# First attention layer: the value projection moved from the first gap to the gap of the turned inputs, sharing its turn of the PSUM bank

### Which function is being tuned?

```python
x = x + layernorm(attn(layernorm(x)))      # first layer, x: (16, 256, 128)
# attn(x):
qkv = einsum('bld,ed->ble', x, w_qkv) + b_qkv          # q, k, v: (16, 256, 16 heads, 8)
p = softmax(einsum('blhc,bmhc->bhlm', q, k) / sqrt(128))
heads = einsum('bhlm,bmhc->blhc', p, v).reshape(16, 256, 128)
return einsum('bld,ed->ble', heads, w_o) + b_o + x
# then: second layer with attention (4 heads) and top-1 experts
```

### What was edited?

The values of batch i are projected in group 1, behind the attention product and the turned inputs, and nothing but scores is left in group 0. For iterations 2 to 13 the turned inputs of batch i+2 and the values of batch i take one turn of `misc` together: the inputs go to its first half, the values to its second, `full` is raised once, behind the values, and `free` once, when ScalarE has copied both. In iterations 14 and 15 there are no inputs to turn and the values have a turn of their own. ScalarE's copies move to group 1 likewise.

```diff
         for i in range(LAST + 2):
-            for what, b in (("v", i), ("xT", i + 2), ("q", i + 2), ("k", i + 2), ("out", i - 1)):
+            for what, b in (("xT", i + 2), ("v", i), ("q", i + 2), ("k", i + 2), ("out", i - 1)):
                 if 0 <= b <= LAST and (what, b) not in turns:
                     turn(what, b)
+                if what == "v" and 2 <= i and i + 2 <= LAST:
+                    turns[("v", i)] = turns[("xT", i + 2)]
...
+        def shares(b):
+            return 4 <= b <= LAST
...
             def prep_x(b):
...
-                last.then_inc(S["full"], 1)
+                if not shares(b):
+                    last.then_inc(S["full"], 1)
...
             def prep_v(b):
                 begin("v", b)
-                token_major(xnT[:, b % 2, :], 0)
+                token_major(xnT[:, b % 2, :], 0, int(shares(b + 2)))
...
-                    if g == 0 and i >= 2 and here:
-                        prep_v(i)
                     if g == 1 and done:
                         attend(i - 1, 3)
                     if g == 1 and fits(i, 2):
                         prep_x(i + 2)
+                    if g == 1 and i >= 2 and here:
+                        prep_v(i)
...
             def turned_x(b):
...
-                A.activation(xnT[:, b % 2, :], misc[:, 0:L1], ACT.Copy).then_inc(S["free"], 1)
+                last = A.activation(xnT[:, b % 2, :], misc[:, 0:L1], ACT.Copy)
+                if shares(b):
+                    last.then_inc(S["xnT_ok"], 1)
+                else:
+                    last.then_inc(S["free"], 1)
...
             def values_in(b):
                 ready("v", b)
                 act.wait_ge(S["av_done"], count(4 * (b - SLOTS + 1)))
+                lo = L1 if shares(b + 2) else 0
+                if shares(b + 2):
+                    act.wait_ge(S["xnT_ok"], b + 2 - 3)
                 A.activation(v32[:, b % SLOTS, :, :, 0:C1],
-                             misc[:, 0:2 * P].rearrange("p (a h c) -> p a h c", a=2, c=C1),
+                             misc[:, lo:lo + L1].rearrange("p (a h c) -> p a h c", a=2, c=C1),
                              ACT.Copy).then_inc(S["free"], 1)
...
-                    if g == 0 and i >= 2 and here:
-                        values_in(i)
                     if g == 1 and fits(i, 2):
                         turned_x(i + 2)
+                    if g == 1 and i >= 2 and here:
+                        values_in(i)
```

More of the change, by code:

```diff
@@ L89, in first_layer @@
                  "full", "free", "q_ok", "k_ok", "km_ok", "v_ok", "v_zero", "a_full", "a_free",
-                 "turned", "norm_ok", "heads_ok", "onT_ok", "mrow0", "mrow1", "b_full", "b_free", "av_done", "o_ev", "rden_ok", "x1_ok", "stored",
+                 "turned", "norm_ok", "heads_ok", "onT_ok", "xnT_ok", "mrow0", "mrow1", "b_full", "b_free", "av_done", "o_ev", "rden_ok", "x1_ok", "stored",
                  "part_ok", "bias_ok"]
@@ L106, in turn @@
         def turn(*name):
-            turns[name] = len(turns)
+            turns[name] = len(set(turns.values()))
         turn("w")
@@ L186, in prep_qk, with token_major @@
                     made.then_inc(S["full"], 1)
-            def token_major(lhs, k):
-                for c in range(2):
-                    last = T.matmul(misc[:, c * P:(c + 1) * P], lhs[:, c * P:(c + 1) * P], wvo[:, k, :],
+            def token_major(lhs, k, half=0):
+                for c in range(2 * half, 2 * half + 2):
+                    last = T.matmul(misc[:, c * P:(c + 1) * P], lhs[:, c % 2 * P:(c % 2 + 1) * P], wvo[:, k, :],
                                     start=True, stop=True)
```

### Where does the old version spend its time?

How to read it: one execution, slowest core, us unless ns; L and a number is a source line. 1 busy time by engine, 2 the same in 40 slices (tenths; PEclk the granted TensorE clock), 3 DMA queues, 4 the chain that set the end, 5 groups by cost and what they waited for, 6 DMA issues and landing times. The chain is left out here.

```text
span 647.5 us, 16117 instructions
## 1 busy us (share of the span) xinstructions
PE 530.5 (82%) x5228; PEld 398.6 (62%) x5228; DVE 454.8 (70%) x1285; ACT 373.4 (58%) x989; POOL 327.1 (51%) x543
## 2 busy tenths in 40 slices
PE   2899999999999999999917888887766229999920
PEld 2576666666665566666506777776655229999920
DVE  2265789888888888888534888886786605788870
ACT  1215676676676576676604988866772015677750
POOL 5141134444456555421245367767888710377776
PEclk9999999999999999999956999979995559999975
DMA  4200523110000010010110000000000222234333
GB/s 107 72 2 2 164 68 53 23 23 17 19 15 9 18 20 19 19 19 19 36 32 32 2 1 2 2 3 9 17 23 29 73 60 67 45 49 63 35 33 33
DMA packets 38100, 21.63 MB, mean 33 GB/s; under 512 B 13433, under 2 KB 36353, under 8 KB 38018
## 3 DMA queue, kind: packets, MB, share of 16 engines
q1 hardware_dynamic: 18544, 10.65, 7.2%
q0 software_dynamic: 6640, 4.92, 5.4%
q10 hardware_dynamic: 12834, 5.04, 3.1%
HBM read 10.11 MB, written 8.12 MB: 28 GB/s over the span
## 5 line engine op out<-in xcount | busy, mean ns | idle before, releaser
L331 DVE TENSOR_REDUCE nmax<-psA 128x2 f32<-128x512 f32 x256 | 164.9, 686 | 62.3 <-PE psA L209 61.7
L493 ACT ACTIVATE pr<-psB 128x512 f32<-128x512 f32 x250 | 136.0, 595 | 93.7 <-PE psB L226 93.6
L209 PE MATMUL psA<-km,qp 24*128 24x256 f32 x768 | 127.9, 429 | 2.2 <-DVE nmax L331 1.7
L226 PE MATMUL psB<-q,km 26*128 26x256 f32 (+1 forms) x752 | 111.6, 413 | 0.4 <-DMA q<-mT 0.4
L209 PEld LDWEIGHTS psA<-km,qp 24*128 24x128 f32 x768 | 80.9, 199 | 34.7 <-DVE nmax L331 23.2
L1602 POOL DMA_INDIRECT out<-wz,ys x39 | 63.5, 1628 | 54.4 <-ACT wz L1557 45.6
L586 POOL TENSOR_TENSOR km<-kraw,rows_of 128x768 f32<-128x768 f32 x16 | 23.5, 1468 | 120.6 <-ACT kraw L468 113.0
L226 PEld LDWEIGHTS psB<-q,km 26*128 26x128 f32 (+1 forms) x752 | 69.7, 190 | 1.5 <-DMA q<-mT 0.8
L240 PE MATMUL psO<-pr,v 128*32 128x256 f32 x1024 | 69.3, 389 | 0.1
L1165 ACT ACTIVATE prob<-psS,nbias 128x128 f32<-128x128 f32 x128 | 45.6, 381 | 12.5 <-DVE nbias L984 12.4
L1458 DVE TENSOR_TENSOR hT<-psH,e_nb1T 128x512 f32<-128x512 f32 x39 | 27.0, 692 | 31.7 <-PE psH L1419 23.8
(11 more groups left out here) (198 smaller groups left out, 1173.6 us busy)
## 6 DMA issues: line engine op xcount, KB each, us to landing
q<-mT SPq DMA_DIRECT2D x256, 1.0 KB
ys<-y_sorted SPq DMA_DIRECT2D x39, 72.0 KB, 1.9
e_w<-W ACTq DMA_DIRECT2D x1, 2048.0 KB
e_w<-W ACTq DMA_DIRECT2D x4, 512.0 KB
xs<-x_all SPq DMA_DIRECT2D x16, 128.0 KB
out<-x_all SPq DMA_DIRECT2D x15, 128.0 KB, 3.7
x_all<-x SPq DMA_DIRECT2D x1, 1536.0 KB, 9.0
out<-wz,ys POOLq DMA_INDIRECT x39
```

The source lines that it names most:

```text
L209: last = T.matmul(psA[:, (16 * b + n) % 3, c * L1:(c + 1) * L1], query_part(b, h, depth, c), keys(b, h, depth, slice(0, L1)), start=True, ...
L226: last = T.matmul(bank_of(b, h)[:, c * L1:(c + 1) * L1], keys(b, h, depth, slice(c * P, (c + 1) * P)), queries(b, h, depth, slice(0, L1)), ...
L331: V.tensor_reduce(nmax[:, b % 2, hf, :, at], psA[:, (16 * b + n) % 3, :].rearrange("p (c m) -> p c m", c=2), AX.X, ALU.max, negate=True).t ...
L493: A.activation(pr[:, h % PRING, :, :].rearrange("p c l -> p (c l)"), bank_of(b, h), ACT.Exp, scale=SCALE1).then_inc(S["b_free"], 1)
```

### How fast was the old version?

| | |
|---|---|
| time, median of 3 (lowest to highest) | 648.04 us (647.04 to 653.3) |
| profiled execution: its time, its span | 649.26 us, 647.5 us |
| busy share of the span: PE, DVE, ACT, POOL | 82%, 70%, 58%, 51% |
| 215 to 255 us (40 us): PE, DVE, ACT busy | 39.14, 34.46, 26.66 us |
| 255 to 295 us (40 us): PE, DVE, ACT busy | 39.95, 33.16, 28.52 us |
| reductions of the maxima (L331), mean of one, of 256 | 686 ns |
| value projections (L191, 4 instructions a batch), median of one | 275 ns |
| granted TensorE clock, 215 to 255 and 255 to 295 us | 1.00, 1.00 |

### What was predicted before the run?

TensorE was taken to set the pace of the first layer's loop, busy 39 to 40 of every 40 us. Twelve iterations at 0.45 us plus 0.6 us for iteration 14 made 6 us: 648 + 6 = 654 us, range 647 to 657.5.

### Did it help?

The kernel now needs 1.2% more time.

The changed kernel takes 658.02 us (median of four runs, 656.06 to 659.18); the kernel before, run beside it and counted with its earlier runs, takes 649.25 us. The ratio is 1.0125, with an interval of 1.0064 to 1.0185: slower by 8.1 us, give or take 3.9. The profiled execution took 658.99 us, its span is 657.2 us.

A forecast was written before the change was run, and what follows sets the result against it.

The forecast's parts named there:

- Taking the values out of group 0 gains about zero: Group 0: the values' 0.64 us on TensorE were hidden under a wait, so removing them gains about zero.
- The first reduction of group 0 is what holds group 1: Group 1's second-head maximum scores need the bank VectorE's first reduction (0.69 us) frees; the rest stand behind them.
- the sum: TensorE's chain: twelve iterations at 0.45 us, 5.4 us; iteration 14, 0.6 us; the last about nothing; 6 us.
- The values add about 0.45 us in group 1: Group 1, nothing hiding them: of 0.64 us, about 0.2 us is a change of work the inputs already pay.
- The later copies cost 0.1 us at most: ScalarE's input copy waits for the values; both copies end near 266.5, as the queries' products come up: 0.1 us at most.
- Iteration 14 pays 0.6 us, the last about nothing: Loop's end: iteration 14 pays the change of work alone, 0.6 us; the last iteration about nothing.

### Why was the prediction right in sign and in the main cost, with one of two waits named, and a little low?

**Main cause.** The kernel became slower because the values were moved from a gap behind which TensorE had to wait anyway, where they cost nothing, to one behind which it goes straight on, where they cost 0.44 us in each of twelve iterations. With only the value matmuls put back into group 0 of the changed kernel, the time was that of the kernel before (ratio 1.0011, 0.9983 to 1.0039), against 1.0125 for the change; the period of an iteration (from one `onT` activation of ScalarE, which runs once in each, to the next) fell from 17.45 to 17.00 us, where the kernel before has 16.94.

**"Taking the values out of group 0 gains about zero": right.** With the value matmuls left out of the kernel before altogether, the period stayed at 16.94 us. In the kernel before, in the changed one and in the one with the values put back alike, TensorE takes 3.00 us from the scores of group 0 to the attention product of group 1; without values the first head's scores start early and the rest wait.

**"The first reduction of group 0 is what holds group 1": half of it.** The prediction named one wait. With that reduction cut to half of its keys the stretch stayed at 2.99 us. With the first exponential cut to half instead it stayed at 3.00 us, and with both it fell to 2.78 us and the period by 0.22 us. VectorE's reduction frees the bank of the second head's maximum scores, ScalarE's exponential that of the last head's scores; the reduction starts 0.12 us earlier and takes 0.69 us, the exponential takes 0.60, so they end together. This did not harm the sum, since neither lets the group go sooner, but as a plan to speed up the reductions it would have failed. The Trainium skill, in "TensorE: Matmul & The Clock Gate", "Part 2: What happens when you issue a matmul", says that matmuls stay in program order while only weight loads are pulled ahead. By that rule one head that waits for a bank holds up all heads behind it, and in this the trace agrees: with the change the first head's scores start at 269.37 us, and the exponentials' scores of a head whose own bank was free begin only at 270.30. It does not agree for single matmuls: the code gives all four matmul instructions of one head before those of the next, but where no head has to wait, in group 2 of the changed kernel, the first ones of the four heads all start between 273.19 and 273.25 us, in other rows of the array each, and the second ones from 273.51 on. There the measurement decides: what was kept in order is the heads at a wait, and not every matmul.

**"The values add about 0.45 us in group 1": right.** Inputs and values together take 0.81 us against 0.37 for the inputs alone, 0.44 us more.

**"The later copies cost 0.1 us at most": right as a bound, but left out of the sum.** The queries' products wait for ScalarE to copy inputs and values one after the other; group 2 takes 2.23 us against 2.16, 0.07 us more. The shared turn with the matmuls elsewhere costs 0.06. This is the term that the sum had at nothing: an iteration became 0.515 us longer instead of 0.45, which over twelve of them is 0.8 us.

**"Iteration 14 pays 0.6 us, the last about nothing": near.** They became longer by 0.65 and 0.23 us.

**The sum.** Predicted were 6 us; the loop lost 12 x 0.515 + 0.65 + 0.23 = 7.1 us, and the measured ratio is worth 8.1 us, between 4.2 and 12. The forecast itself, 654 us, is 0.9% above the kernel before; the largest chance (0.51) stood on a change within 1%, and the smaller one of slower by over 1% (0.43) came true. The median of 658.02 us lies half a microsecond above the range's top of 657.5, but the kernel before also stood higher beside it, at 649.25 instead of 648.04 us. The spans of the two profiled executions differ by 9.7 us; of these, 1.4 us were there before the change acts (the first `onT` activation starts at 82.77 against 81.40 us) and about 1.2 us arose where the clock was halved for longer, shown below.

**What stays open.** The kernels without value matmuls took 654.3 and 654.39 us, 6 us more than the kernel before, although their periods are 16.94 and 17.00 us. The values put back show that the loop is not the reason; their altered results and a lower granted clock go with it, and which of them causes it was not tried. Their profiled executions show the clock lower for longer, in different places. In that of the kernel before without value matmuls the three long iterations of the loop (see the last section) took 59.96 us instead of 56.85, with the clock at its lower level for 10.2 us of them instead of 3.4. In that of the changed kernel without them these took 56.87 us, but the last two iterations of the loop took 21.26 us instead of 18.94, with 3.4 us at the lower clock where the kernel before had none.

### What carries over to other kernels?

Before moving work out of a gap, look at what ends the wait behind it: if the engine resumes at a fixed distance from the start of another engine's work, what stands in the gap is free as long as it ends before the engine could resume, and it costs time in a gap behind which the engine goes straight on (here 0.44 us for four matmuls). When two rings of banks are drained by two engines in step, shortening one drain shows nothing; halve both before calling the engine itself the limit. Judge a change of 0.5 us an iteration by the period of the loop in the trace, which in undisturbed iterations repeats to 0.01 us, and not by one whole time, which here spreads over 5 us.

### What did the runs show of the hardware that was not expected?

**A product of VectorE is slow beside a sum of GpSimd.** In three iterations after one another the loop is longer for another reason than the change, in the kernel before as in the one after. GpSimd then adds up biases for the experts, and VectorE's product `on` beside it, which else takes 0.29 us, takes 2.21. Rows of the kernel before: such a sum, the `on` beside it, and a later `on` without one:

```profile
222.16 2.37 POOL L626 TENSOR_TENSOR e_bias<-e_bias,e_part 128x1024 f32<-128x1024 f32 x1
...
222.47 2.21 DVE L355 TENSOR_TENSOR on<-oT,rden 128x128 f32<-128x128 f32 x1
...
250.71 0.29 DVE L355 TENSOR_TENSOR on<-oT,rden 128x128 f32<-128x128 f32 x1
```

The slow product begins during GpSimd's sum and ends 0.15 us behind it (224.68 and 224.53 us); so it does all three times, before and after. No run here took the sum away, so that it causes the slow product is read from these times alone. The next reduction of maxima starts only after the product (224.60), and TensorE waits for that reduction. The `onT` activations around these iterations start at 199.94, 219.97, 238.44 and 256.79 us before, and at 204.91, 223.83, 245.68 and 264.53 after. Where the clock stays at full speed such an iteration takes 18.47 or 18.35 us before instead of 16.94, and 18.92 or 18.85 after instead of 17.45: 1.4 to 1.5 us more.

**TensorE's clock falls inside the loop.** It falls to its lower level while the engine is busy, and for a different length from one execution to the next. Windows of the kernel before, then of the one after (us from the start, length, busy us of the engines, granted clock, DMA):

```profile
core 0: us, PE busy (x) PEld busy (x) DVE busy (x) ACT busy (x) POOL busy (x), PEclk, DMA share, GB/s
207.35:210.76 3.41, 3.41 (x32) 1.66 (x29) 2.15 (x7) 1.64 (x4) 2.44 (x7) 0.50 0.01 2
```

```profile
230.64:237.46 6.82, 6.82 (x48) 4.52 (x50) 3.44 (x9) 2.73 (x6) 3.51 (x8) 0.50 0.06 12
```

A granted clock of 0.50 is 1.2 instead of 2.4 GHz; it held for 3.4 us before and for 6.8 us after. In the 3 us ahead of it and behind it the granted clock was 1.00. Both falls come 2 to 3 us behind the end of one of GpSimd's sums, after which TensorE had stood idle for 0.39 us; whether this brings them about was not tried.

The three long iterations together took 6.0 us more than three undisturbed ones before (56.85 us against 3 x 16.94) and 7.3 us more after (59.62 against 3 x 17.45). The iteration with the lower clock took 20.03 us before and 21.85 us after, so the clock cost about 1.6 us before and 3.0 us after. The other 4.3 to 4.4 us of either stand with the three slow products of VectorE.

The whole times go with the clock too. Of the twelve executions with the values put back, the three at a mean granted clock of 0.901 to 0.904 took 653.1 to 653.4 us, one at 0.906 took 650.6 us, and the eight at 0.913 to 0.924 took 645.7 to 649.7 us.
